# Layer-0 experts: expert values as an in-place moving operand, expert numbers loaded by TensorE

## The edit

The ring in `xn` holds keys alone: VectorE and ScalarE copy 128 columns a slot where it was 256. TensorE loads the four expert numbers of a group into its registers, between the up matmuls of group n-1 and the wait ahead of the down matmuls of group n-2, and each down matmul reads the values as its moving operand in `arena`, at an address from a register. A ring entry is free once the up matmuls of its group are done, where it was the down matmuls.

```diff
             free = xtok[:] if half is None else xn[:].rearrange("p (t d) -> p t d", d=D)
             up_now, down_now = (free[:, 16 * i:16 * (i + 1), :].rearrange("p (r s) d -> p r s d", r=4) for i in range(2))
-            if half is not None:
-                pair_now = xn[:].rearrange("p (r s c) -> p r s c", r=4, s=BL)
-                up_now, down_now = (pair_now[:, :, :, i * D:(i + 1) * D] for i in range(2))
...
                 if used(n, 4):
-                    eng.wait_ge(s("down"), n - 3)
+                    eng.wait_ge(s("down" if half is None else "up"), n - 3)
...
                     for j, e in zip(range(a, b), chosen):
-                        last = copy(pair_now[:, r % 4, j, :], arena[:, bass.ds(e * (2 * D), 2 * D)])
+                        last = copy(up_now[:, r % 4, j, :], arena[:, bass.ds(e * (2 * D), D)])
...
                 def down(n, r):
+                    if half is not None:
+                        _, chosen = nc.values_load_multi_w_load_instructions(row[0:1, bass.ds(n * G, G)], engines=[mybir.EngineType.PE],
+                                                                             min_val=0, max_val=E0 - 1)
                     pe.wait_ge(s("hidden"), n + 1)
                     if used(n, 2):
                         pe.wait_ge(s("rows_out"), n - 1)
                     for j in range(G):
                         dst = PS[4 + r % 2][:, j * P:(j + 1) * P]
                         for f in range(FB):
-                            last = pe.matmul(dst, hidden[:, r % 2, j * FB + f, :], down_now[:, r % 4, j * FB + f, :],
+                            values = down_now[:, r % 4, j * FB + f, :] if half is None else arena[:, bass.ds(chosen[j] * (2 * D) + D, D)]
+                            last = pe.matmul(dst, hidden[:, r % 2, j * FB + f, :], values,
                                              start=(f == 0), stop=(f == FB - 1 and down_bias is None))
...
+                if half is not None:
+                    pe.wait_ge(sem(f"experts{L}_in"), loaded)
                 over_groups(pe, step)
```

## What the kernel has to compute

```python
def _L0_ffn_ref(x, expert_sel, keys, values):
    N_HEADS = 4
    logits = xf @ expert_sel.T                      # xf: 4096 tokens x 128
    sel = jax.nn.sigmoid(logits)
    sel_val, sel_idx = jax.lax.top_k(sel, N_HEADS)
    gates = ...                                     # sel_val at sel_idx, else 0
    h = jnp.einsum('nd,kde->nke', xf, keys)         # keys: 64 x 128 x 128
    scores = jax.nn.relu(h) * gates[:, :, None]
    out = jnp.einsum('nke,kev->nv', scores, values) # values: 64 x 128 x 128
```

## The kernel as it stood

| | us |
|---|---|
| median of 3 runs | 1203.41 (1198.02 to 1205.64) |
| the profiled execution, its own time | 1200.0 |
| its span in the profile | 1197.9 |
| TensorE matmul busy | 941.0 (79%) |
| VectorE busy | 749.5 (63%) |
| ScalarE busy | 443.8 (37%) |
| first half of the experts, first copy of weights to last matmul | about 219 to 299 |
| second half | about 306 to 389 |

### One profiled run, no edit

The page is one execution under the profiler, slowest core; times in us unless marked ns, Lnnn a source line. Parts: engine busy times, 40 slices in busy tenths (PEclk is TensorE's granted clock), DMA queues, the critical chain, the costliest instruction groups (busy, mean ns, idle before and its releaser), DMA issues.

```text
span 1197.9 us, 18721 instructions
## 1 busy us (share of the span) xinstructions
PE 941.0 (79%) x5336; PEld 678.5 (57%) x5338; DVE 749.5 (63%) x1934; ACT 443.8 (37%) x857; POOL 486.8 (41%) x547
## 2 busy tenths in 40 slices
PE   6747687699699387788694688999487888888886
PEld 5523333699689155446461455998263787774342
DVE  2974434455355568877445235776466899886887
ACT  4311223466466165565441233333021333323231
POOL 2277777100630477730001700221631999990000
PEclk9858899799899578988796798999577999998998
DMA  9985651476786122210070710111110000000000
GB/s 294 282 225 159 212 172 53 139 220 201 196 238 204 42 51 53 51 29 1 0 211 11 231 41 21 55 55 46 44 29 1 1 1 1 2 1 9 18 18 27
DMA packets 166651, 109.14 MB, mean 91 GB/s; under 512 B 13153, under 2 KB 154817, under 8 KB 166578
## 3 DMA queue, kind: packets, MB, share of 16 engines
q1 hardware_dynamic: 155042, 85.64, 24.9%
q0 software_dynamic: 10592, 21.48, 6.3%
q10 hardware_dynamic: 944, 1.14, 0.3%
HBM read 56.71 MB, written 51.51 MB: 90 GB/s over the span
## 4 chain that ended last, share of the span: by engine, by line
PE 45%; DVE 24%; POOL 11%; DMA 8%; issue 6%; ACT 5%; SPq 1%; DVEq 0%; POOLq 0%; ACTq 0%
PE psum L1244 7%; PE psum L1255 6%; POOL arena L2154 4%; DVE arena L2499 4%; DMA work<-Xs 4%; PE psum L1234 3%; PE psum L947 3%; PE psum L937 3%; PE psum L2406 2%; PE psum L940 2%; POOL arena L2149 2%; POOL arena L2343 2%; DMA arena<-kernel_pad 2%; DVE work L1672 2%; POOL arena L2334 2%
## 5 line engine op out<-in xcount | busy, mean ns | idle before, releaser
L1120 POOL DMA_INDIRECT xtok<-Ys,place x128 | 124.8, 975 | 184.2 <-SPq L1217 89.4
L906 POOL DMA_INDIRECT Xs<-xtok,place x128 | 126.2, 986 | 81.3 <-DVE place L796 43.2
L1180 DVE COPY xn<-arena 128x256 f32 x192 | 46.4, 297 | 79.9 <-issue 79.9
L2406 PE MATMUL psum<-work,xn 128*128 128x512 f32 x128 | 68.3, 670 | 16.4 <-DVEq L2503 16.3
L1284 ACT ACTIVATE work<-psum 128x512 f32<-128x512 f32 (+1 forms) x104 | 49.3, 474 | 84.4 <-PE psum L1255 42.5
L1234 PE MATMUL psum<-cst,work 128*128 128x128 f32 x296 | 55.7, 298 | 22.3 <-DMA work<-Xs 22.0
L2499 DVE SCALAR_TENSOR_TENSOR arena<-psum,arena 128x128 f32<-128x128 f32 x256 | 69.2, 343 | 4.7 <-DVE arena L2499 3.9
L1244 PE MATMUL psum<-work,xn 128*128 128x128 f32 x512 | 70.4, 282 | 1.2 <-ACT xn L1290 1.1
L1255 PE MATMUL psum<-xn,work 128*128 128x128 f32 x512 | 67.6, 275 | 0.0
L1244 PEld LDWEIGHTS psum<-work,xn 128*128 128x128 f32 x512 | 64.3, 197 | 2.3 <-ACT work L1278 1.9
L1278 ACT ACTIVATE work<-psum 128x512 f32<-128x512 f32 (+1 forms) x104 | 49.1, 472 | 36.7 <-PE psum L1234 36.2
(11 more groups left out here) (416 smaller groups left out, 2264.8 us busy)
## 6 DMA issues: line engine op xcount, KB each, us to landing
Xs<-arena SPq DMA_DIRECT2D x32, 512.0 KB, 6.4
work<-Xs SPq DMA_DIRECT2D x64, 256.0 KB, 3.0
Ys<-work SPq DMA_DIRECT2D x64, 256.0 KB, 2.4
arena<-kernel_pad SPq DMA_DIRECT2D x8, 1024.0 KB, 6.8
Xs<-xtok,place POOLq DMA_INDIRECT x160, 2.3
Xs<-arena SPq DMA_DIRECT2D x10, 256.0 KB, 4.6
work<-Xs SPq DMA_DIRECT2D x40, 64.0 KB, 1.8
Ys<-work SPq DMA_DIRECT2D x40, 64.0 KB, 1.5
```

What stands on the lines that cost most here:

```text
L906: pool.indirect_dma_start(out=Xs0[h], out_offset=bass.IndirectOffsetOnAxis(ap=place0[k][:, t:t + 1], axis=0), in_=xtok[:, t, :], in_offset ...
L1120: pool.indirect_dma_start(out=got0[:, t % RING0, k, :], out_offset=None, in_=Ys0[t // TH], in_offset=bass.IndirectOffsetOnAxis(ap=place0[k ...
L2406: pe.matmul(PS[4 + n % 4][:], cols(xn, b)[:, t * P:(t + 1) * P], experts[:, 4 * D * i:4 * D * (i + 1)], start=True, stop=True).then_inc(s( ...
```

## Expected

The prediction took TensorE's matmuls, 2.22 us a group, as the bound and its sequencer's work as 2.3 to 2.7 us; 0.3 us more a group over 64 groups, 19 us, gave 1222 us, range 1199 to 1260.

## Timing with the edit

Change in run time: +2.2%.

The kernel after takes 1230.24 us (median of 4 runs, 1228.28 to 1236.92) against 1204.53 for the kernel before: ratio 1.0224, 95% interval 1.017 to 1.0277, so slower by 1.7 to 2.8%. The profiled execution took 1231.63 us, its span is 1229.6.

The account below looks back on a forecast made before the run.

Parts of the forecast that it names:

- TensorE's array as the bound of the experts: Expert stage: turn, up and down matmuls follow without a gap, 2.22 us a group, 142 us over 64 groups.
- the copies of VectorE and ScalarE as off the path: Expert stage: halving these copies removes nothing from TensorE's path, as the matmuls keep their number and size.
- a separate 19 us: Expert stage: waiting for rows from HBM, 19 us, most of what the matmuls leave of some 160 us.
- TensorE's own instruction stream: Where the added cost lies: load, register steps and matmul addresses, about 1.9 us a group.
- the loads would mostly hide: TensorE's queue: down, turn and up matmuls, at most 2.22 us of work, cover most of the loads.
- after a wait for rows the lead is gone and the loads stand open: TensorE after waiting for HBM rows: nothing hides the loads; 0.3 us more a group taken over the whole.
- The load: TensorE's sequencer: loading four expert numbers takes 1.0 us a group, at about 0.25 us a number.
- The checks' register steps: TensorE's sequencer: a register step of 0.15 to 0.19 us for each number, 0.6 to 0.7 us a group.
- The addresses of the matmuls: TensorE's sequencer: address steps at 0.06 us each, 0.2 to 0.3 us a group.
- Semaphore waits and handing out: TensorE's sequencer: 0.4 to 0.8 us a group on top of about 1.9 us.
- the forecast 2.3 to 2.7: TensorE's sequencer: its whole work for a group, 2.3 to 2.7 us, against 2.22 for the array.
- The likeliest case of 1222 us: Whole kernel: 0.3 us more a group, 19 us over 64 groups; slower by over 1% given 0.63.

## Review

### Why the prediction was right

**What bounds the stage.** The prediction took TensorE's array as the bound of the experts, with turn, up and down matmuls back to back in 2.22 us a group, and the copies of VectorE and ScalarE as off the path. Both hold, but for one thing: the rows from HBM, which the prediction had as a separate 19 us, set the pace of the sequencer in nearly every group of the kernel before (see below). With the values read at fixed addresses and no load on TensorE, the copies were halved all the same and the kernel took 1204.63 us, ratio 1.001 to the kernel before. There was nothing to gain.

**What was added.** The prediction put the cost into TensorE's own instruction stream, and that is where it is. The main cause: for each group TensorE's sequencer now spends about 1.6 us (272.1 to 273.7) on loading and checking four expert numbers, and hands the array no matmul meanwhile; the array, with 2.22 us of work a group, goes through what it holds and then stands ahead of the down matmuls: 0.3 us by the profile, and from the start of up to the start of down it is 0.5 us longer than back to back. The group takes 2.8 us in place of 2.22. Most of the 1.6 us is the check of each number against 0 and 63, four times a register step of 0.15 us, an assertion of 0.018 and the spaces between them, 1.1 us in all. With the checks left out and everything else kept, the kernel took 1203.99 us, ratio 0.9973 (0.9933 to 1.0013) to the kernel before, where with them it took 1230.24, ratio 1.0224. With nothing but the load and its checks added to the kernel before, it took 1218.84 us, ratio 1.0115 (1.0016 to 1.0215), which is 15 us of the 26, or by the interval anything from 2 us to all of it. What the kernel after has beyond that on the same sequencer is the four address steps. Each takes 0.058 us, but with the spaces between them and the matmuls handed out they fill 0.55 us (273.83 to 274.38): from load to load it is 2.9 us with them and 2.3 without. So the checks are the part whose removal was enough, and the address steps are a second part of the same sum, hidden when the checks are gone.

This is how the Trainium skill has it, in Perfetto Trace Analysis, Sequencer Loop: a sequencer reads the next instruction, pushes one for the engine into that engine's queue, and starts executing a control instruction in its own microcode. The trace agrees: between 272.1 and 273.7 us only register work is on record for that sequencer.

**How much of it hides.** The prediction said that the loads would mostly hide behind queued down, turn and up matmuls, at most 2.22 us of work. This step was too favourable. When a load began, at 272.1 us, the down matmuls were ending and the array's next turn began at 272.14: turn and up were all that was left, 1.33 us. The Trainium skill gives TensorE a queue of 64 (TensorE: Matmul & The Clock Gate, Architectural detail: the array is 16× 32×32, not 1× 128×128). The depth was of no use here: the array ran dry in every such group, because the sequencer's own round was longer than the array's. Where that round is shorter, the rows limit the lead. The prediction had this for single waits ("after a wait for rows the lead is gone and the loads stand open"), and it is the rule: in 48 of 56 turns read from the trace of the kernel before, and in 37 of 58 with the load alone added to it, the sequencer went on within 0.07 us of the rows' landing, whatever the queue could have held. In the kernel after it was 9 of 58.

**The terms of the sum.** The load was put at 1.0 us, from 0.25 us a number on the other engines; on TensorE four numbers take 0.333. The checks' register steps were put at 0.6 to 0.7 us; they are 0.6, but with the assertions and the spaces between instructions the four checks take 1.1. The addresses of the matmuls were put at 0.2 to 0.3 us; the steps alone are 0.23, with the spaces 0.55. Semaphore waits and handing out were put at 0.4 to 0.8 us; from the end of the block (273.7) to the start of the next (275.0) it is 1.3 us, less the 0.55 about 0.75. So a load that was put too high stands against checks and addresses that were put too low. The round came out at 2.8 to 2.9 us against the forecast 2.3 to 2.7, and the loss at 26 us (0.4 us a group) against 19 (0.3). The likeliest case of 1222 us was 8 us short of the measured 1230.24. That it came so near is in part luck: the errors nearly cancel.

**What was given back.** 64 groups at 0.58 us more would be 37 us; the stretch of the experts grew by 26.6. TensorE's idle time ahead of the turn, nearly all of it waits for rows from HBM, fell from 19.2 to 13.8 us, which is 5.4 of the difference: a slower group leaves the rows more time to land. Some of the first, unrolled groups of each half show no gap. The rest wasn't taken apart.

**What stays open.** Whether it also counts where in the round a block lies. In the kernel after, register steps, waits and matmuls follow one another in the sequencer for the whole 2.8 to 2.9 us, which is the sum. With the load alone added to the kernel before, the sum is 2.3 us from load to load; groups took 2.2 to 3.2. The group of 2.88 us shows what comes on top: its rows landed late and held the sequencer for 0.7 us ahead of the load, so that the load began with only turn and up left to hide it. Dividing the load in two was meant to settle the question and made the kernel slower, 1291.87 us, since two short loads cost more than one of four; its group of 4.1 us is again the sequencer's sum. No run moved a load of the same length to another place, behind the down matmuls for instance.

### What to carry to other kernels

A register load costs more than its own row: count the register step and the assertion of every number's bounds check, the address step of every operand and the spaces between them, add the sequencer's waits and dispatches, and compare the round with the engine's own work. Ask also what holds the sequencer ahead of the load: here rows that landed late took the lead that was to hide it. On an engine that is already the bound with its instructions back to back, as TensorE was here at 2.22 us a group, that round has to stay below the engine's; here a load without checks did, at 1203.99 us, and one with checks didn't. Work taken off engines that aren't the bound, as the halved copies were here, bought nothing to pay for it (1204.63 us with the halved copies and no load).

### What was not expected of the hardware

The time of a load of expert numbers doesn't simply grow with their count. One number took 278 ns (ScalarE) and three 750 (VectorE), and on TensorE two took 539 but four 333. Four numbers are one block of 16 bytes here; whether width, alignment or something else makes it fast was not tried. A load's time also changed where nothing of it was changed: VectorE's load of three took 750 ns in the median before, 1072 in the kernel after and 1021 with TensorE's load alone added, but 752 in the kernel after without TensorE's checks and 748 with its load in two halves. Why is open. It cost nothing that the traces show: in the kernel after no up matmul waited for VectorE's copies.
